# Two normalisations move from the project stage into the experts stage, and the project stage is pipelined across batches

### What is the reference?

```python
x = x + gb * _L0_ffn_ref(h, ...)                  # experts stage
mod = (_silu(L1_c) @ L1_wmod).reshape(L1_c.shape[0], 6, 1, -1)
sa, ca, ga, sb, cb, gb = (mod[:, 0], ..., mod[:, 5])
h = _layernorm(x, axis=-1) * (1 + ca) + sa        # first normalisation of layer 1
x = x + ga * _L1_attn_ref(h, ...)

def _L1_attn_ref(x, ...):
    res = x
    xn = _ln(x, g1, b1)                           # second normalisation of layer 1
    q = _lin(xn, Wq, bq).reshape(b, n, H, HD) / np.sqrt(HD)
    k = _lin(xn, Wk, bk).reshape(b, n, H, HD)
    v = _lin(xn, Wv, bv).reshape(b, n, R, HD)
    qv = _lin(xn, Wqv, bqv) ...                   # folded with Ws into 16 more columns of v
```

### What does the change do?

Experts stage: once a chunk is added back into x and stored, both normalisations of layer 1 are made on it by VectorE in pieces at the steps q = 0 to 12 of the next chunk; h and, for the second normalisation, two numbers per token (-mean / deviation and 1 / deviation) are stored to DRAM. The preparation of the next chunk moves to q = 13 to 33, the ring of spread weights has three buffers instead of four, and weight_t is single. The last chunk has no next one, so the project stage normalises it by itself. Project stage: loads h and the two numbers, GpSimd makes the rows with one operation a tile, the batches are written out, most buffers are doubled, there are 8 banks and 4 temporaries, and the v products of batch b stand behind the transposes of batch b + 1. The core of the diff (of the rewritten project stage the new lines):

```diff
-    RING, PAIR, LOW_AT = 4, 2, 29
+    RING, PAIR, LOW_AT = 3, 2, 33
...
-        weight_t = [sb(f"weight_t{n}", [P, CHUNK], F32R) for n in range(2)]
+        weight_t = sb("weight_t", [P, CHUNK], F32R)
...
                     def main(c, slot, back, prepare):
                         if back:
                             store(c - 1)
-                        if prepare:
+                            sp.dma_start(mod_rows[:], mod_d[1, (c - 1) // PER_BATCH, 0:2 * DIM].rearrange("(w n) -> w n", n=DIM)
+                                         .partition_broadcast(P)).then_inc(mod_rows_in, 16)
+                        else:
                             load_next(c + 1)
                         for q in range(RING, PAIRS):
                             sp.wait_ge(scaled_ready, at(c, HIDDEN, q - RING + 1))
                             spread_weights(slot, q)
+                            if back and q == 7:
+                                store_h(c - 1, 0)
+                            if back and q == 11:
+                                sp.wait_ge(x_free, at(c - 1, 1, 1))
+                                if prepare:
+                                    load_next(c + 1)
+                                else:
+                                    sp.dma_start(x[:], src[c]).then_inc(res_in, 16)
+                            if back and q == 12:
+                                store_h(c - 1, 1)
+                            if back and q == 15:
+                                store_stat(c - 1)
                         if prepare:
                             store_weights(c + 1, 1 - slot)
                             for q in range(RING):
                                 if PAIRS - RING + q > LOW_AT:
                                     sp.wait_ge(scaled_ready, at(c, HIDDEN, PAIRS - RING + q + 1))
                                 spread_weights(1 - slot, q)
-                        sp.dma_start(x[:], src[c]).then_inc(res_in, 16)
+                            sp.dma_start(x[:], src[c]).then_inc(res_in, 16)
...
-                    chunks(pool, first, lambda c, slot, back, prepare: rsqrt(c + 1) if prepare else None,
-                           lambda: None)
+                    def main(c, slot, back, prepare):
+                        if back:
+                            for n, (of, to) in enumerate(((var, rstd), (var_h, rstd_h))):
+                                pool.wait_ge(ln_var, at(c - 1, 2, n + 1))
+                                pool.tensor_tensor(to, of, power, ALU.pow).then_inc(ln_rstd, 1)
+                        if prepare:
+                            rsqrt(c + 1)
+                    chunks(pool, first, main, lambda: None)
...
-                                {10: turn, 14: route, 28: turn_weights}.get(q, lambda *_: None)(c + 1, 1 - slot)
+                                {18: turn, 21: route, 32: turn_weights}.get(q, lambda *_: None)(c + 1, 1 - slot)
...
-                        return {5: statistics, 7: normalise, 10: low_halves, 15: shift, 18: probabilities, 20: choose,
+                        return {13: statistics, 15: normalise, 18: low_halves, 22: shift, 24: probabilities, 25: choose,
                                 LOW_AT: weights_low}
...
+                    def norm_pieces(c):
+                        def statistics(half):
+                            vec.wait_ge(x_ready, at(c, KT, KT))
+                            for t in range(half * HALF, (half + 1) * HALF):
+                                vec.bn_stats(stats[:, t], x[:, t]).then_inc(vec_step, step.one())
+                        def variance():
+                            statistics(1)
+                            step.wait()
+                            for t in range(CT):
+                                vec.bn_aggr(moments[:, t], stats[:, t]).then_inc(vec_step, step.one())
+                            step.wait()
+                            vec.tensor_scalar(var, moments[:, :, 1], EPS, None, ALU.add).then_inc(ln_var, 1)
+                        def normalise(half):
+                            vec.wait_ge(h_stored, at(c, 32, 16 * half))
+                            for n in range(HALF):
+                                t = half * HALF + n
+                                ins = vec.tensor_scalar(h[:, n], x[:, t], moments[:, t, 0:1], rstd[:, t:t + 1],
+                                                        ALU.subtract, ALU.mult)
+                                if half == 0 or n < HALF - 1:
+                                    ins.then_inc(vec_step, step.one())
+                                else:
+                                    ins.then_inc(x_free, 1)
+                        def first_half():
+                            vec.wait_ge(ln_rstd, at(c, 2, 1))
+                            newton_rsqrt(vec, step, rstd, var, scratch)
+                            step.wait()
+                            normalise(0)
+                        def second_half():
+                            vec.wait_ge(x_stored, at(c, 16, 16))
+                            normalise(1)
+                        def modulate(half):
+                            step.wait()
+                            if half:
+                                vec.wait_ge(x_free, at(c, 1, 1))
+                            vec.wait_ge(mod_rows_in, at(c, 16, 16))
+                            vec.tensor_tensor(h[:], h[:], mod_rows[:, SCALE_A].unsqueeze(1).to_broadcast([P, HALF, DIM]),
+                                              ALU.mult).then_inc(vec_step, step.one())
+                            step.wait()
+                            vec.tensor_tensor(h[:], h[:], mod_rows[:, SHIFT_A].unsqueeze(1).to_broadcast([P, HALF, DIM]),
+                                              ALU.add).then_inc(h_ready, 1)
+                        def statistics_h(half):
+                            vec.wait_ge(h_ready, at(c, 2, half + 1))
+                            for n in range(HALF):
+                                vec.bn_stats(stats[:, half * HALF + n], h[:, n]).then_inc(vec_step, step.one())
+                        def variance_h():
+                            statistics_h(1)
+                            step.wait()
+                            for t in range(CT):
+                                vec.bn_aggr(moments_h[:, t], stats[:, t]).then_inc(vec_step, step.one())
+                            step.wait()
+                            vec.tensor_scalar(var_h, moments_h[:, :, 1], EPS, None, ALU.add).then_inc(ln_var, 1)
+                        def finish():
+                            vec.wait_ge(ln_rstd, at(c, 2, 2))
+                            newton_rsqrt(vec, step, rstd_h, var_h, scratch)
+                            step.wait()
+                            vec.scalar_tensor_tensor(moments_h[:, :, 0], moments_h[:, :, 0], -1.0, rstd_h,
+                                                     ALU.mult, ALU.mult).then_inc(vec_step, step.one())
+                            step.wait()
+                            vec.tensor_copy(moments_h[:, :, 1], rstd_h).then_inc(stat_ready, 1)
+                        return {0: lambda: statistics(0), 1: variance, 3: first_half, 4: lambda: modulate(0),
+                                5: lambda: statistics_h(0), 8: second_half, 9: lambda: modulate(1), 10: variance_h,
+                                12: finish}
                     def main(c, slot, back, prepare):
                         b = c // PER_BATCH
                         if back:
                             add_back(c - 1)
                         pieces = prepare_pieces(c + 1, 1 - slot) if prepare else {}
+                        if back:
+                            pieces.update(norm_pieces(c - 1))
...
+    T_USES, QK_USES, BANKS, TMPS = CHUNKS * KT, 2 * KT * CHUNKS, 8, 4
+    LAST = BATCH - 1
+    uses = [("T", 0, u) for u in range(T_USES)]
+    for b in range(BATCH):
+        uses += [("Q", b, n) for n in range(QK_USES)]
+        if b < LAST:
+            uses += [("T", b + 1, u) for u in range(T_USES)]
+        uses += [("V", b, t) for t in range(TILES)]
+    number = {use: n for n, use in enumerate(uses)}
...
+                def load_h(b):
+                    count = TILES if b < LAST else CT
+                    past(sp, rows_ready, TILES * (b - 1))
+                    sp.dma_start(h[b % 2][:, 0:count], src_h[b, :, 0:count]).then_inc(h_in[b % 2], 16)
+                    sp.dma_start(stat[b % 2][:, 0:count], src_stat[b, :, 0:count]).then_inc(h_in[b % 2], 16)
...
+                def rows_of_batch(b):
+                    pool.wait_ge(h_in[b % 2], 32 * (b // 2 + 1))
+                    for t in range(TILES):
+                        own = b == LAST and t >= CT
+                        if own and t == CT:
+                            pool.wait_ge(stat7_ready, 1)
+                        source, col = (h7[:, t - CT], moments[:, t - CT]) if own else (h[b % 2][:, t], stat[b % 2][:, t])
+                        if b >= 2 and t == 0:
```

(129 more changed lines are left out.)

255 lines of the change are left out of this document (103 added, 152 removed).

### What did one profiled run look like?

One profiled execution on the slowest core, in us unless ns is written; L12 is line 12 of the kernel. 1 busy time (PEld: TensorE's weight loads), 2 busy tenths in 40 slices (PEclk: granted clock), 3 DMA queues, 4 the chain that ended last, 5 costly groups with the idle time before them and its releaser, 6 DMA issues. The chain is left out here.

```text
span 3547.9 us, 55251 instructions
## 1 busy us (share of the span) xinstructions
PE 3111.1 (88%) x18240; PEld 2555.4 (72%) x18240; DVE 2299.8 (65%) x4887; ACT 1317.7 (37%) x1835; POOL 885.2 (25%) x879
## 2 busy tenths in 40 slices
PE   3998966999999999935599999999999999976676
PEld 2777755788778777824378888888888888865665
DVE  4776647667666666667666666666666666636776
ACT  1444424233223222213244444444444444434444
POOL 0110110000000000033124444444444444443443
PEclk7999988999999999966699999999999999987888
DMA  3010024223222222224410000000000000010111
GB/s 114 19 36 18 24 70 143 86 78 96 82 86 82 90 84 80 72 99 120 137 35 18 18 18 18 18 18 18 19 19 19 18 18 18 15 30 34 50 50 38
DMA packets 144702, 186.46 MB, mean 53 GB/s; under 512 B 25396, under 2 KB 88500, under 8 KB 144060
## 3 DMA queue, kind: packets, MB, share of 16 engines
q1 hardware_dynamic: 143852, 184.42, 17.3%
q10 hardware_dynamic: 720, 0.40, 0.0%
HBM read 147.64 MB, written 32.90 MB: 51 GB/s over the span
## 5 line engine op out<-in xcount | busy, mean ns | idle before, releaser
L1840 PEld LDWEIGHTS at_out<-at_values,at_prob 128*128 128x128 f32 x8192 | 999.5, 192 | 74.9 <-issue 0.7
L1840 PE MATMUL at_out<-at_values,at_prob 128*128 (+1 forms) x8192 | 1013.9, 276 | 0.0
L1907 DVE TENSOR_REDUCE at_half_max<-at_max 128x1 f32<-128x512 f32 x1024 | 659.3, 686 | 408.3 <-PE at_max L1805 402.5
L1882 ACT ACTIVATE at_prob<-at_score 128x1024 f32<-128x1024 f32 x512 | 524.9, 1025 | 724.2 <-PE at_score L1815 722.4
L1092 ACT ACTIVATE moe_hidden<-moe_hidden,moe_b 128x512 f32<-128x512 f32 x320 | 220.5, 691 | 655.0 <-PE moe_hidden L125 593.6
L1805 PE MATMUL at_max<-at_k_stack,at_q_stack 96*128 96x512 bf16 x1024 | 325.8, 387 | 30.8 <-DMA at_k_stack<-parts_dram 18.7
L1815 PE MATMUL at_score<-at_q_stack,at_k_stack 120*128 120x512 bf16 x1024 | 307.9, 381 | 0.4 <-ACT at_prob L1882 0.4
L1771 POOL TENSOR_TENSOR at_product<-at_mixed,at_weight 128x1024 f32<-128x1024 f32 x64 | 123.0, 1922 | 714.4 <-DVE at_weight L1963 714.4
L123 PE MATMUL moe_hidden<-moe_x_t_hi,moe_w_hi 128*128 128x512 f32 x640 | 257.1, 402 | 25.1 <-PEq L922 19.9
L1208 DVE TENSOR_TENSOR moe_hidden<-moe_hidden,moe_spread 128x512 f32<-128x512 f32 x256 | 176.7, 690 | 151.3 <-ACT moe_hidden L1092 149.0
L125 PE MATMUL moe_hidden<-moe_x_t_hi,moe_w_lo 128*128 128x512 f32 x640 | 255.2, 399 | 0.0
(11 more groups left out here) (361 smaller groups left out, 5192.0 us busy)
## 6 DMA issues: line engine op xcount, KB each, us to landing
moe_spread<-expert_weights_dram SPq DMA_DIRECT2D x512, 128.0 KB, 2.9
parts_dram<-pj_parts SPq DMA_DIRECT2D x16, 768.0 KB, 3.5
at_q_stack<-parts_dram SPq DMA_DIRECT2D x384, 32.0 KB, 1.7
at_k_stack<-parts_dram SPq DMA_DIRECT2D x384, 32.0 KB, 1.7
moe_x<-x_ga_dram SPq DMA_DIRECT2D x16, 512.0 KB, 4.3
moe_load_staging<-in_moe_w_dram SPq DMA_DIRECT2D x16, 512.0 KB, 5.2
ga_x_ln<-in_x_dram SPq DMA_DIRECT2D x4, 1024.0 KB, 5.6
ga_x_res<-in_x_dram SPq DMA_DIRECT2D x4, 1024.0 KB, 5.3
```

Source lines behind the costliest of these rows:

```text
L1840: mm = pe.matmul(bank[:, place:place + V_USED], prob[head.half][:, j, t * P:(t + 1) * P], values[:, b * TILES + j, 0:V_USED], start=(j == ...
L1882: act.activation(prob[scoring.half][:, t], score_ps[t % 2][:], ACT.Exp).then_inc(prob_ready, 1)
L1907: vec.tensor_reduce(half_max[:, t, half:half + 1], max_ps[half][:], X_AXIS, ALU.max).then_inc(max_read, 1)
```

### How long did it take before?

| what | value |
| --- | --- |
| median of 3 runs | 3543.12 us (3542.08 to 4085.91) |
| the profiled execution: its own time, its span | 3549.84 us, 3547.9 us |
| busy share of the span: PE, DVE, ACT, POOL | 88%, 65%, 37%, 25% |
| mean granted TensorE clock | 0.928 of full |
| last product of the experts stage | starts at 1511.96 us |
| first transposes of the project stage | start at 1553.9 us |
| first product of the attention stage | starts at 1749.81 us |
| spread weights in the experts stage, from issue to landing | 2.9 us, median of 512 issues |

### Did it help?

New time over old: 0.9758, so faster.

| what | before | after |
| --- | --- | --- |
| median | 3545.22 us | 3458.08 us (3455.84 to 3460.92) |
| ratio to before | | 0.9758, 95% interval 0.9738 to 0.9777 |
| span of the profiled execution | 3547.9 us | 3454.9 us |
| experts stage: last product of y starts | 1511.96 us | 1507.69 us |
| project stage: first q product starts | 1560.10 us | 1529.29 us |

The change made the kernel 86 us faster (0.0242 of 3543 us). The first product of the attention stage comes 93.0 us earlier, as much as the spans differ, so nothing behind the project stage gained or lost. The one run of before of 4085.91 us was disturbed and is left out of the ratio. Without it the median of before is 3543.12 us. The profiled execution of before took 3549.84 us, 6.7 us more than that median, so the two traces lie 93 us apart and the medians 86 us.

A forecast was written before the change was run, and what follows sets the result against it. TensorE was taken to bound the experts stage and VectorE the project stage. 3543 less 73 us saved in the project stage plus 4 charged in the experts stage gave 3474, likeliest 3472 us, 8 times in 10 between 3448 and 3500.

The forecast's parts named there:

- VectorE sets the project stage: Project stage: VectorE sets the end, 19.08 of 20 us busy, with TensorE busy 6.69 us at 0.68 of its clock.
- A batch at 24 to 26 us: Project stage, per batch: splits 15.6, low halves 4.5, value rows 2, bubble 1 to 2, about 24 us; 26 with the clock.
- The clock drops once a batch: Project stage: TensorE waits for value rows and last transposes, its clock drops to half once a batch, 2 us more.
- The start: Head of the project stage: shorter by one normalisation, so the first q product comes near 1541.
- The batches together: Project stage after the first q product: 41 us for the first batch, 2 x 26, then 24, ending near 1658.
- The experts stage: charged 4 us: Experts stage: about 13 us more VectorE per chunk, in parts shorter than a 2.8 us step; 0.5 us charged per chunk.
- The risk that did not come: Experts stage: spread weights 0.5 us late in each of 29 steps of 8 chunks, 116 us, kernel at 3586 us.
- GpSimd beside VectorE: Project stage: with GpSimd's modulation go VectorE's slow passes beside it, at 736 and 814 ns.

### Why the prediction came true, and where its terms were off

**Direction and size.** It forecast 3472 us, 71 us less than before, in a range of 3448 to 3500; the kernel takes 3458.08 us, 86 us less by the ratio 0.9758 (0.9738 to 0.9777). The main cause is that both normalisations of seven chunks of eight left the project stage, in which VectorE set the pace. That stage went from 219.1 to 130.5 us, with VectorE's busy time down from 162.82 to 94.89 us. With the order of the batches, the four banks and the two temporaries put back as they were, and only the normalisations gone (on VectorE and GpSimd, and the buffers doubled), 62 of the 86 us stayed. With the old VectorE passes put back alone, without GpSimd's share and without the serial start, 31 us came back. The three largest misses of the forecast lie on the same side: the start was 7.5 us too long, the batches 7.7, and 4 us were charged for the experts stage. The median is 14 us below the forecast.

**VectorE sets the project stage: right.** The prediction took this from a 20 us stretch with VectorE busy 19.08 us. A steady batch lost 20.8 us of VectorE's busy time and 24.9 us of its length. With the old passes back on VectorE, 39.7 us of work, the stage grew by 30.6 us. The Trainium skill says in Perfetto Trace Analysis, Optimization Strategy, that a kernel can have regimes with different most-contended engines and that interleaving them can pay. This trace agrees: the experts stage has TensorE busy for 120.00 of 120 us with VectorE at 78.21, the project stage has VectorE busy for 19.08 of 20 us with TensorE at 6.69, and moving VectorE's work from the one to the other shortened the second by more than that work and lengthened the first by nothing that its trace shows.

**A batch at 24 to 26 us: right.** The eight splits, the low halves, the value rows and a bubble were summed to 24 us, with 2 us for TensorE's clock. Batches 1 and 2 took 25.5 and 24.1 us. Batch 2 is 14.9 us of splits (1.8 each, not 1.95 and a wait of 0.5), 4.2 of low halves, 1.8 of value rows and a bubble of 3.2, the wait of the next first split for ScalarE. The bubble is longer than the 1 to 2 us expected because the price of the clock, 1.2 us, lies in it and does not come on top.

**The clock drops once a batch: right, its price a little high.** TensorE waits for the last transposes to be taken out, ahead of the next batch's products. Timeline of TensorE in the changed kernel at the end of a batch:

```profile
1612.74 0.27 PE L125 MATMUL pj_bank<-pj_w_v_hi,pj_x_t_lo 128*128 128x146 f32 x1
1615.05 0.34 PE L123 MATMUL pj_bank<-pj_w_v_hi,pj_x_t_hi 128*128 128x146 f32 x1 [2.04 <-ACT pj_x_t_hi L1627]
...
1617.75 0.72 PE L123 MATMUL pj_bank<-pj_x_t_hi,pj_w_q_hi 128*128 128x512 f32 x1
1618.27 0.63 PE L124 MATMUL pj_bank<-pj_x_t_lo,pj_w_q_hi 128*128 128x512 f32 x1
...
1622.53 0.40 PE L125 MATMUL pj_bank<-pj_x_t_hi,pj_w_q_lo 128*128 128x512 f32 x1
```

Ahead of the wait TensorE makes its small products at 2.4 GHz (granted clock 1.00), 0.11 us apart. After the 2.04 us of idle time, and one of 0.33 us behind it, the q products go at 1.2 GHz (granted clock 0.50), 0.43 us apart, until 1622.5, and then at 2.4 GHz, 0.23 us apart: some ten products at 0.2 us more each, the 2 us that were charged. Only the six products of the first bank stand ahead of the next split, so VectorE waits some 1.2 us longer for it, and that is the price here. The Trainium skill describes these two levels in TensorE: Matmul & The Clock Gate, What's actually happening: the slow one is the state of rest and activity lifts it. The trace agrees.

**The start: the term that was mis-sized.** The prediction put the first q product near 1541 us. It started at 1529.29, and the experts stage had ended 4.3 us earlier than before, so the start was about 7.5 us too long in the sum. Those 4.3 us are no gain of the change that the runs show: with the changed experts stage that stage took 948.5 to 951.2 us in five executions, and 950.7 before. The step that failed is that the start is shorter by one normalisation: both are gone from it, and GpSimd's modulation between them. In the kernel before ScalarE took the weights at 1530.7 us and then idled until 1555.2 for the transposes. In the changed kernel it takes them at 1524.4 us, and the first transposes start at 1524.3: weights and rows arrive together, and the loads set this start (GpSimd waits for them until 1521.95 us, then makes the first rows). The time from the end of the experts stage to the first split fell from 52.1 to 25.5 us, the largest single piece of the 88.6 us. The slow link there was the chain of statistics, power, normalisation, modulation and again statistics, which ran through VectorE and GpSimd with nothing beside it, and not the loads of the kernel before.

**The batches together: 7.7 us too long.** From the first q product to the last value row the sum had 117 us (41 + 52 + 24), the trace has 109.3. From q product to q product the first batch took 38.8 us (41 expected), the middle ones 25.5 and 24.2 (26 each), and the last 20.9 us to its last value row (24). The last was given the low halves of a middle batch, 4.2 us in the trace, but no batch follows it that would need them.

**The experts stage: charged 4 us, none seen.** With the changed experts stage and the old project stage the kernel took 3542.42 us, ratio 1.0009 (0.9999 to 1.0019), and TensorE was busy for 120.00 of 120 us with VectorE up from 78.21 to 89.31. By the times a cost of up to 7 us stays possible. The work was also less than forecast, 8.5 us a chunk and not 13. The reason given, pieces shorter than a step of 2.8 us in an engine with idle time, was right, but it is how the pieces are spread and not the idle share that makes them free: with four of them in one lump of 6.3 us at step 1 (1.1 us of it a wait for GpSimd) the same work cost 53 us, 32.3 in waits of TensorE and about 19 in its clock behind them. And the room was tighter than the 45 idle us of 130 suggest. A step leaves 1.0 us, and the pieces of steps 1, 3 and 4 take 1.3 to 1.5 us; they fit because TensorE takes a step's values two steps later and the steps between carry less. From step 0 to step 17 VectorE ran almost without a break (two waits of 0.2 us), and at step 2 its result was ready 0.14 us before TensorE took it.

**The risk that did not come.** For the slow side the prediction had the spread weights land late, with a ring of three buffers. They landed in 2.9 us (median) as before. Where VectorE waited ahead of multiplying by them, it waited for ScalarE, 8.1 us in a stretch of 120 us against 16.8 before the change; for the weights themselves it waited 1.4 us in the whole stage (1.0 before).

**GpSimd beside VectorE: right in sign, priced by the trace.** The split's first pass, with two inputs in SBUF, had a mean of 814 ns before and 691 after, the normalising pass 736 ns beside GpSimd and 408 to 412 ns for the same form without it. The Trainium skill says in GPSIMD Engine Reference, Specifications, that the two engines share their SBUF interfaces, with contention for VectorE instructions of two SBUF inputs or of a two-port mode. The trace agrees for the split's pass, which has two inputs there: it takes up to 1.21 us beside GpSimd's modulation and 0.69 without. Beside GpSimd's single pass in the changed kernel it stays at 0.68 us, and the third pass of the split takes 0.92 instead of 0.69. For the normalising pass it shows the slowing, but not in which mode that pass runs. How much of the gain this is, apart from the passes that are gone, was not measured by a run of its own.

**What stays open.** The serial start and GpSimd's share were not put back one by one, and the doubled buffers and the written-out batches stayed in every run with the new project stage. The pieces that were measured (24 us for order, banks and temporaries, 31 us for VectorE's passes, and 26.6 us by the trace up to the first split) add up to 82 of 88.6 us, but they need not be independent. With order, banks and temporaries put back, the stage was 65.5 us shorter than the old one, 26.9 us of that in the start and 38.6 in the batches; of the 38.6, the passes put back on VectorE account for 30.6, and what the other 8 are (GpSimd's share, the doubled buffers) is not shown.

### What carries over to other kernels?

Look for a stage that another engine sets, and move the overloaded engine's work there in small pieces, with steps between them that carry none, so that the engine's results are never later than the other engine wants them; measure that room at the step where it is smallest, not by the share of idle time. A lump pays twice, once by its wait and once by the clock of TensorE behind it. At the head of a stage, add up the chain that runs with nothing beside it: it can be worth more than a steady period.

### What did the runs show that was not expected?

- A wait of 4.63 us in a stretch of products at full clock was followed by 14 products at half clock, 1079.14 to about 1085.3 us, and seven such waits, 32.3 us in sum, cost 53 us.
- Work that was put back on the engine that sets the pace cost less than its own length: 39.7 us of VectorE's busy time made the stage 30.6 us longer, as 10.6 us of its waits at the heads of the batches vanished.
- The new order of transposes and v products gained nearly nothing in the steady batches (26.1 and 23.1 us in the old order, 25.5 and 24.1 in the new) and 8.4 us in the first, which carries extra work of VectorE.
